# Chunk 0 of a Mamba and mixture-of-experts kernel: the spread of B and C of step g + 2 issued on TensorE in front of slot g's matrix-exponential units

**Profile.** The page is one execution under the profiler, slowest core; times in us unless marked ns, Lnnn a source line. Parts: engine busy times, 40 slices in busy tenths (PEclk is TensorE's granted clock), DMA queues, the critical chain, the costliest instruction groups (busy, mean ns, idle before and its releaser), DMA issues. The chain is left out here.

```text
span 469.7 us, 7256 instructions; the slowest of 8 cores (462.1 to 469.7 us)
## 1 busy us (share of the span) xinstructions
PE 358.0 (76%) x2416; PEld 286.9 (61%) x2416; DVE 340.4 (72%) x607; ACT 306.0 (65%) x704; POOL 250.3 (53%) x241
## 2 busy tenths in 40 slices
PE   3068693768778675989695897878689899898992
PEld 2037582646666554768483785667467678777781
DVE  2046999956567896889979999997998995533233
ACT  1045564779999667799485989568268573483821
POOL 2004254567279753775885685678348676233200
PEclk9999976969998987799897999989789999999998
DMA  6785212132122000000000000000000000000000
GB/s 148 182 230 95 57 40 84 46 90 89 47 90 91 0 0 2 1 0 1 1 3 1 1 0 2 23 1 1 1 1 1 23 3 2 0 2 24 0 1 23
DMA packets 21825, 16.52 MB, mean 35 GB/s; under 512 B 9622, under 2 KB 18972, under 8 KB 21788
## 3 DMA queue, kind: packets, MB, share of 16 engines
q1 hardware_dynamic: 19340, 13.96, 11.2%
q10 hardware_dynamic: 2448, 2.10, 1.5%
HBM read 15.00 MB, written 1.05 MB: 34 GB/s over the span
## 5 line engine op out<-in xcount | busy, mean ns | idle before, releaser
L552 POOL TENSOR_TENSOR y<-y,ring 128x512 f32<-128x512 f32 x63 | 80.7, 1281 | 36.6 <-DVE ring L1377 36.4
L762 PE MATMUL hp<-xn,w1h 128*128 128x256 f16 x512 | 91.3, 287 | 11.3 <-issue 5.8
L494 POOL TENSOR_TENSOR hid<-full,hid 128x512 f16<-128x512 f32 x56 | 66.4, 1189 | 54.0 <-ACT hid L1014 53.6
L1013 ACT ACTIVATE full<-hp,b 128x256 f32<-128x256 f32 x128 | 61.8, 483 | 42.3 <-PE hp L762 41.1
L1371 DVE TENSOR_TENSOR_SCAN ring<-ring,state,u_bank 128x256 f32<-128x256 f32 x96 | 68.2, 736 | 4.7 <-issue 0.4
L762 PEld LDWEIGHTS hp<-xn,w1h 128*128 128x128 f16 x512 | 50.5, 104 | 26.4 <-ACT hid L1014 6.9
L1014 ACT ACTIVATE hid<-hp,b 128x256 f16<-128x256 f32 x128 | 62.1, 485 | 0.0
L914 ACT ACTIVATE ring<-dts,neg_a 128x256 f32<-128x256 f32 x128 | 54.9, 496 | 1.6
L1365 DVE TENSOR_TENSOR u_bank<-dtx,bc_bank 128x512 f32<-128x512 f32 x64 | 44.0, 688 | 14.5 <-PE bc_bank L647 14.4
L762 PE MATMUL hp<-xn,w1l 128*128 128x256 f16 x256 | 52.0, 287 | 0.0
L783 PE MATMUL ep<-weh,hid 128*128 128x256 f16 x192 | 48.1, 287 | 2.4 <-DVE na L1275 2.4
(11 more groups left out here) (243 smaller groups left out, 774.2 us busy)
## 6 DMA issues: line engine op xcount, KB each, us to landing
stg<-in_L_ffn_ew_dram SPq DMA_DIRECT2D x12, 512.0 KB, 3.5
stg<-in_L_ffn_aw_dram SPq DMA_DIRECT2D x4, 512.0 KB, 7.9
xr<-in_L_attn_x_dram SPq DMA_DIRECT2D x4, 256.0 KB, 9.7
ring<-in_L_wmod_dram SPq DMA_DIRECT2D x1, 1024.0 KB, 9.8
out_dram<-nr SPq DMA_DIRECT2D x4, 256.0 KB, 2.2
ring<-in_L_wmod_dram SPq DMA_DIRECT2D x1, 512.0 KB, 6.8
ring<-in_L_attn_W_in_dram SPq DMA_DIRECT2D x1, 512.0 KB, 7.7
hid<-in_L_ffn_gens_dram ACTq DMA_DIRECT2D x2, 256.0 KB, 9.3
```

Of the source, the lines that this page charges most:

```text
L494: G.tensor_tensor(hidl[:, j % 4, mm, :], full[:, p % FULL, :, :], hidh[:, j % 4, mm, :], ALU.subtract).then_inc(s_hlo_p, 1)
L552: G.tensor_tensor(y[:, sc % 2, :, :], y[:, sc % 2, :, :], product(i), ALU.add).then_inc(s_y, 1)
L762: last = M(o, wpart[:, k, ms], xpart[:, k, :], start=(i == 0), stop=(i == 5))
L1013: A(full[:, p % FULL, tile, :], src, ACT.Gelu, bias=b1[:, h:h + 1], scale=1.0 / WS)
```

**Starting point.**

| what | us |
|---|---|
| median of 3 runs | 479.17 |
| lowest, highest | 475.86, 481.26 |
| the profiled execution's own time | 471.3 |
| its span on the slowest core | 469.7 |
| TensorE busy in the span | 358.0 (76%) |
| VectorE busy | 340.4 (72%) |
| ScalarE busy | 306.0 (65%) |
| GpSimd busy | 250.3 (53%) |

**Reference program.**

```python
# Mamba: per token t, for 256 channels d and 16 states n
def step(h, inp):
    xt, dtt, Bt, Ct = inp
    dA = jnp.exp(dtt[:, :, None] * A)
    h = h * dA + (dtt * xt)[:, :, None] * Bt[:, None, :]
    y = jnp.einsum('bdn,bn->bd', h, Ct) + xt * D
    return (h, y)
...
# feed-forward: rotation of the experts' sum
def _rotate(x, gens):
    for i in range(NROT):          # NROT = 4
        x = x @ expm(gens[i])      # gens[i]: 256 x 256
    return x
...
x = x + ga * attn(layernorm(x) * (1 + ca) + sa)
x = x + gb * ffn(layernorm(x) * (1 + cb) + sb)
```

**Change tried.** TensorE's order within chunk 0's slots. Before, the spread of step g + 1 opens slot g, that is, it stands behind the units at the end of slot g - 1. After, slot -1 spreads steps 0 and 1; in slots 0 to 16 the spread of step g + 2 stands at the end of slot g, in front of that slot's units; from slot 18 on the order is as before. `UNITS_END` is 18, one more than the last slot that has units. The work, the waits inside `spread` and the units are the same.

```diff
             FILL[slot], left = FILL.get(slot, []) + left[:count], left[count:]
         assert not left
+        UNITS_END = max(FILL) + 1
...
             for slot in range(SLOT0, SLOT1):
                 n, f, sc, b, m, q, z = at(slot)
-                if -1 <= slot < STEPS - 1:
-                    if slot == -1:
-                        smalls(slot, EARLY)
+                if slot == -1:
+                    smalls(slot, EARLY)
+                    spread(0)
+                    spread(1)
+                if UNITS_END <= slot < STEPS - 1:
                     spread(slot + 1)
                 if slot != -1:
                     smalls(slot, EARLY)
...
                 feed_forward(m, q, 1)
                 smalls(slot, LATE)
+                if 0 <= slot < UNITS_END - 1:
+
+                    spread(slot + 2)
                 fill(slot)
```

**Outcome.** New time over old: 1.0293, so slower.

| | before | after |
|---|---|---|
| median, us (4 runs each) | 477.51 | 486.94 |
| lowest, highest, us | 469.92, 481.26 | 485.74, 488.25 |
| the profiled execution, us | 471.3 | 486.85 |
| span of its slowest core, us | 469.7 | 485.3 |
| granted TensorE clock, its eight cores | 0.915 to 0.927 | 0.814 to 0.881 |

The ratio is 1.0293, 95% interval 1.0172 to 1.0413; the ratio of the two medians is 1.0197. Two things lie in this difference: a loss in chunk 0, and a granted clock that was lower in the measurement of the new kernel (last row, two profiles). Timed again later beside the kernel before, when the cores of both had like clocks, the medians were 479.41 us (13 runs) and 474.67 us (16 runs), a ratio of 1.0100.

A forecast was written before the change was run, and what follows sets the result against it. The prediction took VectorE to bound chunk 0 from 59 to 99.6 us, then ScalarE's full stretch. Gain about 0 and 2.5 us of new waiting on 479.2 us gave about 481.5 us, range 475.5 to 486.0.

The forecast's parts named there:

- a delay in slot 0: Chunk 0, slot 0: its two units wait for step 0's product, about 2.5 us of new waiting on VectorE.
- The step that failed: Chunk 0, step 18: the output projection VectorE needs stands behind the same units on TensorE as before; expected gain about 0.
- VectorE's waits for the spread were not on the path: Chunk 0, from 102 us: removing VectorE's 14.4 us in eight waits gains about 0, since ScalarE's work is full there.
- the prediction's rival, that all come back: VectorE's spread waits are on the path: all 14.4 us return, giving 465 us; chance of faster by over 1% 0.13.
- The way it was to pass: Slot 0's 2.5 us passes through GpSimd's y sums and convolution, where ScalarE waits 3.46 us, into ScalarE's full stretch.
- The fear of the same in slot 4: Slot 4's units also wait for their step's product: another 2.5 to 3.5 us, 485 us; slower by over 1% 0.24.
- The sum: Whole kernel: 479.2 us before plus 2.5 us of new waiting gives about 481.5 us.

**Why the prediction of a small loss was wrong.**

The prediction was 481.5 us, 0.5% over the 479.2 us then known for the kernel before, with a range to 486.0; the measured time was 486.94 us against 477.51, ratio 1.0293 (1.0172 to 1.0413). It forecast a delay in slot 0 and no more. The step that failed put nothing on the output projection: the prediction held that it comes no later, and so missed a second delay, in slot 15. The lower clock in that measurement, about half of the difference, was not forecast either.

**The main cause.** The spread is the pair of matmuls that brings B and C of a step onto all partitions, and a unit is one of the matrix-exponential products at the end of a slot. Putting the spread of step g + 2 in front of slot g's units makes those units, and all of TensorE's work behind them, wait for VectorE's product of step g. In two of 17 slots that product is late enough to cost time. With the new order in slots 0 and 15 alone, the kernel took 479.49 us and with the whole change 479.41 us, against 474.67 us before on the same chip; with the new order in the other slots alone it took 474.77 us against 474.38, ratio 1.0017 (0.996 to 1.0074). At an equal granted clock the change costs 4.2 to 4.7 us of a core's span.

**Right: VectorE's waits for the spread were not on the path, as far as the change removed them.** They were 14.4 us in the profile before (95 to 215 us), and the prediction's rival, that all come back, would have given 465 us. The new order in slots 1 to 14 and 16 alone cut them to 7.8 to 10.0 us on four cores (14.4 to 15.9 us on the same four before) and took VectorE from step 4 to step 14 in 1.7 us less. The chunk's output projection, which is TensorE's and follows ScalarE's full schedule (40.63 of 42.20 us busy), came no sooner: 100.6 against 100.3 us from step 0. VectorE just waited longer for it. What the waits that stayed are worth was not measured.

**Right: slot 0.** The prediction put 2.5 us on slot 0's two units, which run for 6.3 us and now start behind step 0's product. In the profile after they start at 57.46 us behind a product that ends at 57.00, and VectorE waits 0.82 + 1.82 us for them. With slot 0 changed alone the kernel was slower by 0.55%, 2.6 us (3.1 us by the medians). The way it was to pass holds too: ScalarE's convolution work behind its wait for GpSimd (3.46 us with and without the change) came 38.4 to 38.8 us after step 0's start there, and 35.3 us after it on most cores before. The fear of the same in slot 4 did not come true: without slots 0 and 15 the change cost nothing. The sum added the delay to 479.2 us, which was the median of three runs, and rounded 481.7 down to 481.5; the later medians of the same kernel are 474.4 and 474.7 us. So that the 479.41 us of the later measurement lie near 481.5 is partly luck: the loss there is 4.7 us, and 2.5 us were forecast.

**Wrong: that the output projection stands behind the same units on TensorE as before, and so comes no later.** It stands there, but the units do not start at the same time. The prediction looked for late products only where VectorE is full, up to 99.6 us; from 144.7 us on it saw that TensorE is full (14.95 of 15.30 us) and did not ask what its units would now wait for. Slot 15's units come to wait for step 15, and before step 15 VectorE runs chunk 2's normalisation, which waits for GpSimd: 2.33 us in the profile before. Step 15's product ended at 149.6 us there, and the units had started at 146.50. Those two times, both in the profile before, give a delay of 3.1 us; in the profile after TensorE waited 3.62 us, and the projection came to VectorE 16.5 us after step 15's start in place of 11.8. At like clocks (a later profile of the kernel after) it was 15.3 in place of 12.0 us, means of eight cores. That the normalisation is what holds it up was shown by moving it behind step 15: from step 14 to the projection the changed kernel then took 21.7 us in place of 25.3 (before: 20.6).

**Not forecast: slower units behind the wait, on some cores.** In the later profile of the kernel after, all eight cores had the wait of 3.2 to 3.75 us. On five of them slot 15's units behind it took 6.2 to 6.4 us, at a granted clock of 0.55 to 0.56; on three they took 4.7 to 4.9 us at 0.74 to 0.76, no longer than the 5.14 us on the slowest core of the kernel before. The projection came 15.8 to 16.0 us after step 15's start on the five and 14.3 to 14.5 us on the three. By the difference between these cores the wait can cost some 1.5 us more than its length, but not every time.

**Not forecast: the clock of the first measurement.** At a clock of 0.81 to 0.84 the cores of the changed kernel took 484.0 us on average, at 0.84 to 0.89 474.6, at 0.89 to 0.95 469.5, and a run ends with its slowest core. In that measurement 18 of the 40 core spans on record were at 0.81 to 0.84. In the later measurement none of 104 was, and there the medians differ by 4.7 us, or 1.0%, half of the 9.4 us measured first. So about half of the first difference goes with the clock. The low clock was not confined to the reordered slots: from 290 to 380 us of the first profile cores 0 to 3 had 0.80 and cores 6 and 7 0.77, where the kernel before had 0.91 to 0.94 and the later profile of the same changed kernel 0.92 on all cores. Whether the new order had a part in the low clock of the first measurement stays open: the clocks of the kernel before are on record there only for its profiled execution (471.3 us, all cores at about 0.92), which is none of its four timed runs, and those took 469.92 to 481.26 us.

**Also open:** slot 15 alone makes the stretch from step 14 to the projection 3.8 us longer but a core's span by only 1.4 to 1.7 us, and together with slot 0 the projection comes 6.1 us later from step 0 and the time is 4.8 us longer. What gives the rest back was not found.

**What to carry to other kernels.**

Moving an instruction that waits forward on an engine that runs in order moves its wait in front of everything it passes. So for each place where the order changes, take from the profile the time at which the waited-for value is ready and the time at which the passed work started: where the first is later, that work starts later by about the difference (3.1 us from the profile before for slot 15, and a wait of 3.62 us came). How much of it reaches the end has to be measured (1.4 to 1.7 us for slot 15 alone); here two such places out of 17 made the loss. And where the cores of a run differ in granted clock, compare spans at equal clock before you explain a difference.

**What the runs showed of the hardware.**

Behind an idle stretch TensorE's units ran slower on five of eight cores. In the second profile of the kernel after, on its slowest core, TensorE did little for 7.1 us ahead of slot 15's units (busy for 1.60 us, wait of 3.75 us at the end). The units then took 6.30 us at 0.55 of full clock, near the lower of its two levels (1.2 of 2.4 GHz):

```profile
142.70:149.80 7.10, 1.60 (x13) 0.93 0.44 135
150.20:156.20 6.00, 6.00 (x18) 0.55 0.01 3
```

The columns are stretch, length, PE busy (instructions), granted clock, DMA share and GB/s. In the kernel before (slowest core) the like stretch of units, from 146.50 to 151.40 us, had 0.76:

```profile
142.20:146.10 3.90, 1.94 (x15) 0.91 0.45 134
146.50:151.40 4.90, 4.80 (x17) 0.76 0.34 107
```

The Trainium skill says on the page "TensorE: Matmul & The Clock Gate", section "What's actually happening", that the throttled clock is the default and that activity releases it; these rows agree, 0.55 behind the longer idle time and 0.76 behind the shorter. How soon it is released differed: core 2 of the same profile had a like idle stretch, stood at 0.50 from 149.80 to 151.50 us and at 1.00 from 153.00 us on, and its units took 4.80 us, while the slowest core stood at 0.50 from 149.80 to 154.50 us. What sets this was not found.

The first of slot 15's units did not start ahead of the waiting spread though its own operand was there: on the slowest core of that profile ScalarE had made it by 145.86 us, and the spread came at 149.84 us. In the kernel before the units started at 146.50 us, ahead of step 15's product at 149.6. The Trainium skill, page "PSUM — Partial Sum Buffer", section "Engine vs sequencer instructions", says that matmuls start and complete in program order; the trace agrees, with the units at 150.24 us right behind the spread at 149.84.

The granted clock of a core, averaged over a run, differed from core to core and run to run with the same kernel, and cores 0 and 1, 2 and 3, 4 and 5, 6 and 7 mostly had it alike (within 0.02 in 182 of 188 pairs of the kernel before). For the kernel before, cores at 0.84 to 0.89 took 470.5 us and cores at 0.89 to 0.95 took 465.6 us: 4.9 us, as much as the whole change at equal clock.
